# A hybrid block on one core: gate products on GpSimd, early copies for the convolution, and a new split of the last two steps' sums

## The chip, the cores and the metric

The kernel runs on one core of one Trainium2 chip. The metric is the device time of one execution in microseconds (us). Before the change it is 3586.66 us, the median of 3 runs (3583.68 to 3588.65).

## The reference, cut to what matters

The input x has 2 sequences of 2048 rows with 512 columns, all in float32. Four blocks follow each other, each with a layer norm in front and its result added to x.

```python
x = x + attn_a(layernorm(x))    # RWKV time mixing
x = x + ffn(layernorm(x))       # silu(gate) * up, inner width 1376
x = x + mamba(layernorm(x))
x = x + ffn(layernorm(x))

# mamba, inner width 1024, 16 states, 4 taps
x, gate = split(hidden @ in_proj.T)
u = silu(conv(x, 4 taps) + conv_b)
dt_lr, B, C = split(u @ x_proj.T)
delta = softplus(dt_lr @ dt_proj.T + dt_b);  A = -exp(A_log)
h[t] = h[t-1] * exp(delta[t] * A) + (delta[t] * u[t]) * B[t]   # for each of 16 states
y[t] = sum over states of h[t] * C[t]
out = ((y + u * D) * silu(gate)) @ out_proj.T
```

## The kernel before, in words

The 4096 rows are worked on in 16 chunks of 256. A first part does the RWKV block for all chunks. The second part, about which the change is, has a step `i` for each chunk: the Mamba block of chunk `i`, and beside it feed-forward blocks of other chunks (two in steps 0 to 13, where the flag `f1` is set, one in steps 14 and 15). Channels lie on the 128 partitions in 8 tiles `m` of 256 columns (time), and two such tiles are a pair, 128x512. Each engine has its own program, written out by hand, and engines wait for each other by semaphores. An engine works strictly in its program's order.

The opening of a step. TensorE has already computed the input product of the chunk into the PSUM buffers `W[0]` and `W[1]`, at the end of the step before. ScalarE's `taps(k, q)` (lines 950 to 961) copies pair `q` from `W` to `xext`, the buffer with three columns of the chunk before in front of it, and writes the product of the last tap, plus bias, to `U` (line 960, also from `W`). Pairs 0 and 1 are done between the last state copies of the step before (lines 1061 to 1064), pairs 2 and 3 first thing in the step. VectorE's `conv(i, q)` (line 1294) adds the other three taps from `xext`, six instructions for each pair, and ScalarE's `smooth(q)` (line 967) applies silu. TensorE computes half 0 of the gate (`gate(0)`, which overwrites `W[0]` and so waits for the taps of pairs 0 and 1, line 1169), then the projections of `U` pair by pair (lines 1176 and 1180). ScalarE's program there reads: smoothing 0 and 1, silu of gate half 0 (line 980), `skip` 0 and 1 (line 974: `yacc` = `U` times D, where the sums begin), smoothing 2 and 3, `skip` 2 and 3, copy of the low-rank part `dtl` (line 994), copy of B and C to `bcS` (line 997), softplus. `bcS` is stored to HBM and loaded back as `BC`, spread over all partitions, by SyncE's queue (lines 827 and 835). VectorE forms delta and `U` times delta (line 1340), and with the first `BC` row GpSimd begins.

The scan part has 64 rounds `e`, state `n = e // 4` and pair `j = e % 4`. GpSimd's `outer` (line 890) makes `dBu`, ScalarE (line 1033) the exponents in PSUM (`D`), VectorE two scans (line 1348) and the product with C (`times_c`). The sum over states goes to `yacc`: for some pairs by GpSimd from a buffer `prod` (lines 1367 and 903, the last state column being copied by ScalarE, line 1021), for the others by VectorE alone (lines 1356, 1370 and 1379). `pool_pairs` says how many of the four pairs are GpSimd's: three in steps with `f1`, so 48 sums, and two in steps 14 and 15, so 32.

When all sums of chunk `i` are there, `gate_y(i, h)` multiplies half `h` of `yacc` (128x1024) with the gate `sgm` (line 1278). VectorE does it in the next step, behind the tap products of pair 1 and of pair 3. `skip` of the next step overwrites `yacc` and waits for it (line 972), and so does the projection of TensorE with `w_o` (line 1148). For chunk 15 it stands behind the last step (line 1449).

VectorE also has the norm statistics in the opening (lines 1244 to 1254; the root of the variance is GpSimd's, line 872). TensorE's further work in a step is the delta product, gate half 1, the projection of the chunk before, and the feed-forward products (lines 1095 and 1129).

Of the kernel before, what the change touches and what calls it, by code (L numbers as in the profile page):

```python
# [5 lines left out]
ALU = mybir.AluOpType  # L6
ACT = mybir.ActivationFunctionType
# [33 lines left out]
def hybrid_block_kernel(  # L41
# [37 lines left out]
    with ExitStack() as ctx:  # L79
# [688 lines left out]

        def pool_pairs(f1):
            return 3 if f1 else 2  # L770

# [4 lines left out]
        def pool_sums(i):  # L776

            return S * (3 * i - steps_less(i))

        def dve_sums(i):  # L780

            return S * (i + steps_less(i))

# [4 lines left out]
        with nc.Block() as block:  # L788
# [77 lines left out]
            @block.gpsimd  # L866
            def _(pool):
                def root(L):

                    pool.wait_ge(n_veps, L + 1)  # L870
                    pool.wait_ge(n_done, TT * L)
                    nc.gpsimd.tensor_tensor(rstd[:], veps[:], mhalf[:], ALU.pow).then_inc(n_rstd, 1)  # L872

                def step(i, back, f1, more):
                    at = places(f1)
                    if f1:
                        root(norm_no(*early(i)))

                    def outer(e):

                        n, j = divmod(e, 4)
                        slot = n % 3
                        if j == 0:
                            pool.wait_ge(bc_loaded[slot], 16 * ((6 if slot == 0 else 5) * i + n // 3 + 1))
                        if e < 4:
                            pool.wait_ge(m_du, 4 * i + e + 1)
                        else:

                            pool.wait_ge(s_scan, 2 * NE * i + 2 * (e - 3))
                        nc.gpsimd.tensor_tensor(dBu[e % 4][:], U[:, 2 * j:2 * j + 2, :], BC[slot][:, 0:1, :].to_broadcast([P, 2, CH]),  # L890
                                                ALU.mult).then_inc(s_dBu, 1)

                    def add(e):

                        n, j = divmod(e, 4)
                        r = pool_pairs(f1) * n + j
                        pool.wait_ge(s_prod, NE * i + e + 1)
                        if r == 0:
                            pool.wait_ge(m_skip, ME * (i + 1))
                        if n:  # L900
                            pool.wait_ge(s_acc, pool_sums(i) + r - pool_pairs(f1) + 1)
                        y = yacc[:, 2 * j:2 * j + 2, :]
                        nc.gpsimd.tensor_tensor(y, y, prod[r % 2][:], ALU.add).then_inc(s_acc, 1)  # L903

                    for e in range(4):
                        outer(e)
                    for e in range(NE):
                        if e + 4 < NE:
                            outer(e + 4)
                        if e % 4 < pool_pairs(f1):  # L910
                            add(e)
                        if e == F2_STAT:
                            root(norm_no(*late(i)))
                        if more and e == at["m_stat"]:
                            root(norm_no("M", i + 1))

                first_gpsimd(pool, lambda: root(0))
                root(1)
                steps_b(step, pool)
                root(norm_no("F2", NC - 1))  # L920

            @block.scalar
            def _(act):
# [25 lines left out]

                def taps(k, q):  # L950

                    act.wait_ge(m_x, 2 * k + q // 2 + 1)
                    act.wait_ge(m_cc, k + 1)
                    src = W[q // 2]
                    a = 2 * (q % 2)
                    N_.activation(xext[:, 2 * q:2 * q + 2, KC - 1:], src[:, a:a + 2, :], ACT.Copy).then_inc(m_ext, 1)
                    act.wait_ge(s_dBu, NE * k)
                    for h in range(2):
                        m = 2 * q + h
                        N_.activation(U[:, m, :], src[:, a + h, :], ACT.Identity, bias=cb[:, m:m + 1],  # L960
                                      scale=cw[:, m, KC - 1:KC]).then_inc(m_tap, 1)

                def step(i, back, f1, more):
# [17 lines left out]

                    taps(i, 2)
                    taps(i, 3)
                    smooth(0)
# [31 lines left out]
                    def save(e):  # L1016

                        n, j = divmod(e, 4)
                        if j < pool_pairs(f1):
                            act.wait_ge(s_prod, NE * i + e + 1)  # L1020
                            N_.activation(hc[:, n, 2 * j:2 * j + 2], D[:, 2 * j:2 * j + 2, CH - 1], ACT.Copy).then_inc(s_ha, 1)  # L1021

                    for e in range(NE):

                        n, j = divmod(e, 4)
                        if e >= 4:
                            act.wait_ge(s_prod, NE * i + e - 3)
                            save(e - 4)
                            act.wait_ge(s_ha, pool_sums(i) + pool_pairs(f1) * (n - 1) + min(j + 1, pool_pairs(f1)))
                        else:  # L1030
                            act.wait_ge(m_delta, 4 * i + e + 1)
# [16 lines left out]
                        if e == G_LATE:  # L1048
                            gate_silu(1)
                        if f1 and e == F1_EVAC:  # L1050
                            evac(norm_no(*early(i)), SIDE_EARLY)
# [28 lines left out]
                act.wait_ge(x1_stored, 16 * NC)  # L1080
                taps(0, 0)
                taps(0, 1)
                steps_b(step, act)
# [6 lines left out]
            def _(pe):  # L1090
# [70 lines left out]
                def step(i, back, f1, more):  # L1161
# [6 lines left out]

                    pe.wait_ge(m_tap, ME * i + 4)
                    gate(0)  # L1170
# [21 lines left out]
                    if back:  # L1192
                        pe.wait_ge(m_tap, ME * (i + 1))
                        project(i - 1, 0)
# [3 lines left out]
                    if f1:  # L1198
                        E_, L_ = ffn_no(*early(i)), norm_no(*early(i))
                        turn(L_, SIDE_EARLY)  # L1200
                        if back:
                            project(i - 1, 1)
                        else:
                            pe.wait_ge(m_tap, ME)
                        ffn(E_, L_, SIDE_EARLY, (m_res, i), L)
# [26 lines left out]
            def _(dve):  # L1232
# [38 lines left out]

                def gate_y(i, h):

                    dve.wait_ge(s_acc, pool_sums(i + 1))
                    dve.wait_ge(s_prod, NE * (i + 1))
                    dve.wait_ge(m_sg, 2 * (i + 1))
                    g = sgm[i % 2][:, 4 * h:4 * h + 4, :]
                    V.tensor_tensor(g, yacc[:, 4 * h:4 * h + 4, :], g, ALU.mult).then_inc(m_y, 1)  # L1278

                def out_resid(i):  # L1280
# [21 lines left out]
                def step(i, back, f1, more):  # L1302
                    at = places(f1)
                    for h in range(2):
                        conv(i, 2 * h)
                        conv(i, 2 * h + 1)
                        if back:
                            gate_y(i - 1, h)
                    if f1:
# [41 lines left out]
                    def save(e):  # L1351

                        n, j = divmod(e, 4)
                        if j >= pool_pairs(f1):
                            dve.wait_ge(s_scan, 2 * NE * i + 2 * e + 2)
                            V.tensor_copy(hc[:, n, 2 * j:2 * j + 2], D[:, 2 * j:2 * j + 2, CH - 1]).then_inc(s_hd, 1)

                    def times_c(e):

                        n, j = divmod(e, 4)  # L1360
                        h_, r = D[:, 2 * j:2 * j + 2, :], pool_pairs(f1) * n + j
                        c_ = BC[n % 3][:, 1:2, :].to_broadcast([P, 2, CH])
                        dve.wait_ge(bc_loaded[n % 3], 16 * ((6 if n % 3 == 0 else 5) * i + n // 3 + 1))
                        if j < pool_pairs(f1):
                            dve.wait_ge(s_acc, pool_sums(i) + max(r - 1, 0))
                            dve.wait_ge(s_scan, 2 * NE * i + 2 * e + 2)
                            V.tensor_tensor(prod[r % 2][:], h_, c_, ALU.mult).then_inc(s_prod, 1)  # L1367
                        else:
                            dve.wait_ge(s_hd, dve_sums(i) + (4 - pool_pairs(f1)) * n + j - pool_pairs(f1) + 1)
                            V.tensor_tensor(h_, h_, c_, ALU.mult).then_inc(s_hC, 1)  # L1370

                    def add(e):

                        n, j = divmod(e, 4)
                        pair, mine = slice(2 * j, 2 * j + 2), 4 - pool_pairs(f1)
                        dve.wait_ge(m_skip, ME * (i + 1))
                        dve.wait_ge(s_prod, NE * i + e - 3)
                        dve.wait_ge(s_hC, dve_sums(i) + mine * n + j - pool_pairs(f1) + 1)
                        V.tensor_tensor(yacc[:, pair, :], D[:, pair, :], yacc[:, pair, :], ALU.add).then_inc(s_prod, 1)  # L1379

                    for e in range(NE + 4):
# [5 lines left out]
                        if e < NE:  # L1387
                            scan(e, 2 * j + 1)
                        if 2 <= e <= NE + 1 and (e - 2) % 4 >= pool_pairs(f1):
                            add(e - 2)  # L1390
# [56 lines left out]
                steps_b(step, dve)  # L1447
                for h in range(2):
                    gate_y(NC - 1, h)
                out_resid(NC - 1)  # L1450
# [55 lines left out]
```

## Time and profile before

| | |
|---|---|
| median of 3 runs | 3586.66 us |
| profiled execution | 3587.07 us |
| its span | 3585.3 us |
| TensorE busy | 3252.5 us (91%) |
| VectorE busy | 3273.6 us (91%) |
| ScalarE busy | 2451.8 us (68%) |
| GpSimd busy | 2453.0 us (68%) |

Times come from one profiled execution; those in the timelines count from its first instruction. Busy time is the sum of the records of an engine; consecutive records of VectorE overlap by some 0.08 us. PE is TensorE, DVE VectorE, ACT ScalarE, POOL GpSimd. L1294 is line 1294 of the kernel before.

### The profile page before, as it was taken

What the parts mean: (1) busy time and instruction counts of PE and PEld (TensorE: products, weight loads), DVE (VectorE), ACT (ScalarE), POOL (GpSimd) and SP (SyncE); (2) the same over time, 40 slices, a digit from 0 to 9 for tenths busy, and PEclk for the clock granted to TensorE, in tenths of its full rate; (3) what the DMA queues carried; (4) which work ended last, traced back from release to release, by engine and by line L of the source; (5) the groups of instructions that cost most, each with busy time, mean ns of one, the idle gap of its engine ahead of it and who ended that gap; (6) DMA issues with size and microseconds to landing.
All of it is one profiled execution on the core that took longest, in us unless ns stands there. A gap on an engine that the chain in (4) does not pass through costs nothing.

```text
span 3585.3 us, 46171 instructions
## 1 busy us (share of the span) xinstructions
PE 3252.5 (91%) x12672; PEld 2350.0 (66%) x12672; DVE 3273.6 (91%) x6015; ACT 2451.8 (68%) x4760; POOL 2453.0 (68%) x1943
## 2 busy tenths in 40 slices
PE   4889899899999999999999999999999999975738
PEld 4667666676766767676767676767676776753515
DVE  5899884699999999999999999999999999999990
ACT  4777773576767676767677777767677767765640
POOL 0343444396969696969696969696969787866570
PEclk9999999999999999999999999999999999987868
DMA  2122223111111111111111112121211111111110
GB/s 106 59 82 76 80 72 113 57 33 39 42 37 41 39 39 39 40 38 42 39 39 39 47 32 57 25 53 25 53 25 54 28 50 28 51 27 33 26 34 6
DMA packets 119376, 165.35 MB, mean 46 GB/s; under 512 B 8544, under 2 KB 84192, under 8 KB 118624
## 3 DMA queue, kind: packets, MB, share of 16 engines
q1 hardware_dynamic: 119136, 162.63, 16.5%
q8 instruction: 92, 1.51, 0.2%
q14 instruction: 148, 1.21, 0.1%
HBM read 128.39 MB, written 25.69 MB: 43 GB/s over the span
## 4 chain that ended last, share of the span: by engine, by line
POOL 34%; DVE 27%; issue 22%; PE 10%; ACT 4%; DVEq 1%; DMA 1%; POOLq 0%; SPq 0%; ACTq 0%
POOL dBu L890 18%; POOL yacc L903 12%; DVE D L1348 11%; PE W L1095 6%; DVE prod L1367 2%; DVE D L1370 2%; DVE U L1294 1%; DVE dBu L1328 1%; DVE U L1340 1%; PE D L1176 1%; PE D L1180 1%; PE W L1129 1%; DVE delta L1335 1%; ACT L940 1%; POOL NV L301 1%
## 5 line engine op out<-in xcount | busy, mean ns | idle before, releaser
L1348 DVE TENSOR_TENSOR_SCAN D<-D,hc,dBu 128x256 f32<-128x256 f32 x2048 | 1433.2, 736 | 0.0
L890 POOL TENSOR_TENSOR dBu<-U,BC 128x512 f32<-128x512 f32 x1024 | 1294.4, 1275 | 182.4 <-DMA BC<-bc_scratch 145.7
L1033 ACT ACTIVATE D<-delta,A 128x256 f32<-128x256 f32 x2048 | 892.9, 468 | 521.5 <-DVE yacc L1379 491.8
L1095 PE MATMUL W<-nT,wffn 128*128 128x256 f32 x5632 | 1231.3, 381 | 14.4 <-ACT nT L929 14.4
L1095 PEld LDWEIGHTS W<-nT,wffn 128*128 128x128 f32 x5632 | 1062.2, 189 | 190.1 <-ACT nT L929 19.9
L903 POOL TENSOR_TENSOR yacc<-yacc,prod 128x512 f32<-128x512 f32 x736 | 935.7, 1271 | 246.8 <-DVE prod L1367 243.5
L1129 PE MATMUL W<-wffn,hT 128*128 128x512 f32 (+1 forms) x1408 | 617.5, 595 | 13.6 <-DVE hT L1263 13.3
L1095 PE MATMUL W<-nT,win 128*128 128x256 f32 x2048 | 473.1, 393 | 89.8 <-ACT U L960 73.2
L1095 PEld LDWEIGHTS W<-nT,win 128*128 128x128 f32 x2048 | 401.1, 197 | 165.4 <-ACT U L960 79.3
L1367 DVE TENSOR_TENSOR prod<-D,BC 128x512 f32<-128x512 f32 x736 | 491.9, 668 | 0.0
L1129 PEld LDWEIGHTS W<-wffn,hT 128*128 128x128 f32 (+1 forms) x1408 | 263.0, 190 | 333.5 <-issue 307.5
L468 PE MATMUL rvkP<-xnT,wr 128*128 128x256 f32 x1536 | 346.8, 387 | 27.0 <-ACT kk L338 15.6
L468 PEld LDWEIGHTS rvkP<-xnT,wr 128*128 128x128 f32 x1536 | 296.9, 195 | 75.8 <-ACT kk L338 16.4
L1148 PE MATMUL W<-wo,sgm 128*128 128x512 f32 x512 | 227.6, 599 | 62.2 <-DVE sgm L1278 62.2
L1033 ACT ACT_TABLE_LOAD x196 | 251.5, 1283 | 3.5
L940 ACT ACT_TABLE_LOAD x183 | 234.8, 1283 | 3.3
L1021 ACT ACTIVATE hc<-D 128x2 f32<-128x2 f32 x736 | 117.7, 160 | 147.6 <-DVE prod L1367 145.5
L872 POOL TENSOR_TENSOR rstd<-veps,mhalf 128x2 f32<-128x2 f32 x48 | 33.6, 699 | 270.2 <-DVE veps L1249 270.2
L1148 PEld LDWEIGHTS W<-wo,sgm 128*128 128x128 f32 x512 | 97.4, 193 | 174.2 <-issue 173.4
L1379 DVE TENSOR_TENSOR yacc<-D,yacc 128x512 f32<-128x512 f32 x288 | 192.5, 669 | 2.3
L1370 DVE TENSOR_TENSOR D<-D,BC 128x512 f32<-128x512 f32 x288 | 193.0, 670 | 1.5
L1263 DVE TENSOR_TENSOR hT<-nrm,W 128x512 f32<-128x512 f32 x192 | 121.1, 631 | 76.5 <-ACT nrm L940 76.4
(117 smaller groups left out, 3063.2 us busy)
## 6 DMA issues: line engine op xcount, KB each, us to landing
BC<-bc_scratch SPq DMA_DIRECT2D x256, 256.0 KB, 4.6
XM<-x_scratch SPq DMA_DIRECT2D x29, 512.0 KB, 5.1
X<-x_scratch SPq DMA_DIRECT2D x17, 512.0 KB, 3.6
ix<-idx SPq DMA_DIRECT2D x33, 255.0 KB, 2.9
X<-x SPq DMA_DIRECT2D x16, 512.0 KB, 3.4
XR<-x SPq DMA_DIRECT2D x16, 512.0 KB, 3.4
x_scratch<-XR SPq DMA_DIRECT2D x16, 512.0 KB, 3.6
out<-X SPq DMA_DIRECT2D x16, 512.0 KB, 2.8
```

Of the source, the lines that this page charges most:

```text
L468: last = T_.matmul(rvkP[u % 3][:, m % 2, :], wr[:, k, part * H + m * P:part * H + (m + 1) * P], xnT[sf][:, k, :], start=(k == 0), stop=(k ...
L890: nc.gpsimd.tensor_tensor(dBu[e % 4][:], U[:, 2 * j:2 * j + 2, :], BC[slot][:, 0:1, :].to_broadcast([P, 2, CH]), ALU.mult).then_inc(s_dBu, 1)
L903: nc.gpsimd.tensor_tensor(y, y, prod[r % 2][:], ALU.add).then_inc(s_acc, 1)
L940: N_.activation(nrm[0:r[0][1], p % 2, 0:w], W[(side + p) % 2][0:r[0][1], 0:len(r), :].rearrange("p a t -> p (a t)"), ACT.Silu).then_inc(f_ ...
L1033: N_.activation(D[:, m, :], delta[:, m, :], ACT.Exp, scale=A[:, m, n:n + 1]).then_inc(s_dA, 1)
L1095: last = T_.matmul(dst, lhsT, rhs, start=(n == 0), stop=(n == len(terms) - 1))
L1129: return T_.matmul(o[:, t, :], hT[0:r, k, t * P:(t + 1) * P], wd[0:r, k, :], start=(k == 0), stop=(k == MI - 1))
L1148: last = T_.matmul(o[:, t, :], sgm[i % 2][:, k, t * P:(t + 1) * P], wo[:, k, :], start=(k == 0), stop=(k == ME - 1))
L1348: V.tensor_tensor_scan(D[:, m, :], D[:, m, :], dBu[e % 4][:, m % 2, :], hc[:, n, m:m + 1], ALU.mult, ALU.add).then_inc(s_scan, 1)
L1367: V.tensor_tensor(prod[r % 2][:], h_, c_, ALU.mult).then_inc(s_prod, 1)
L1370: V.tensor_tensor(h_, h_, c_, ALU.mult).then_inc(s_hC, 1)
L1379: V.tensor_tensor(yacc[:, pair, :], D[:, pair, :], yacc[:, pair, :], ALU.add).then_inc(s_prod, 1)
```

## The change

Three things change. GpSimd does the gate products, right behind its last sum of a step. The copies to `xext` become a function of their own, `window`; those of pairs 0 and 1 of the next chunk stand behind the exponents of round 62, the taps of all pairs read the copies and not PSUM, and TensorE waits for copies (`m_ext`) and not for taps. In steps 14 and 15 GpSimd has three of four pairs for states with even `n` and two for odd, so 40 sums each.

```diff
-        def pool_pairs(f1):
-            return 3 if f1 else 2
+        def by_pool(f1, e):
+            n, j = divmod(e, 4)
+            return j < (3 if f1 or n % 2 == 0 else 2)
+
+        def upto(f1, e):
+            return sum(by_pool(f1, d) for d in range(e))
...
         def pool_sums(i):
-            return S * (3 * i - steps_less(i))
+            return 3 * S * i - S // 2 * steps_less(i)
 
         def dve_sums(i):
-            return S * (i + steps_less(i))
+            return S * i + S // 2 * steps_less(i)
...
                     def add(e):                                       # GpSimd
                         n, j = divmod(e, 4)
-                        r = pool_pairs(f1) * n + j
+                        r = upto(f1, e)
                         pool.wait_ge(s_prod, NE * i + e + 1)
                         if r == 0:
                             pool.wait_ge(m_skip, ME * (i + 1))
                         if n:
-                            pool.wait_ge(s_acc, pool_sums(i) + r - pool_pairs(f1) + 1)
+                            pool.wait_ge(s_acc, pool_sums(i) + upto(f1, e - 3))
...
+                    def gate_y(h):
+                        pool.wait_ge(s_acc, pool_sums(i + 1))
+                        pool.wait_ge(s_prod, NE * (i + 1))
+                        pool.wait_ge(m_sg, 2 * (i + 1))
+                        g = sgm[i % 2][:, 4 * h:4 * h + 4, :]
+                        nc.gpsimd.tensor_tensor(g, yacc[:, 4 * h:4 * h + 4, :], g, ALU.mult).then_inc(m_y, 1)
...
                     for e in range(NE):
                         if e + 4 < NE:
                             outer(e + 4)
-                        if e % 4 < pool_pairs(f1):
+                        if by_pool(f1, e):
                             add(e)
...
+                    for h in range(2):
+                        gate_y(h)
...
-                def taps(k, q):
+                def window(k, q):                                     # ScalarE
                     act.wait_ge(m_x, 2 * k + q // 2 + 1)
                     act.wait_ge(m_cc, k + 1)
-                    src = W[q // 2]
                     a = 2 * (q % 2)
-                    N_.activation(xext[:, 2 * q:2 * q + 2, KC - 1:], src[:, a:a + 2, :], ACT.Copy).then_inc(m_ext, 1)
+                    N_.activation(xext[:, 2 * q:2 * q + 2, KC - 1:], W[q // 2][:, a:a + 2, :], ACT.Copy).then_inc(m_ext, 1)
+
+                def taps(k, q):
+                    act.wait_ge(m_ext, 4 * k + q + 1)
                     act.wait_ge(s_dBu, NE * k)
-                    for h in range(2):
-                        m = 2 * q + h
-                        N_.activation(U[:, m, :], src[:, a + h, :], ACT.Identity, bias=cb[:, m:m + 1],
+                    for m in (2 * q, 2 * q + 1):
+                        N_.activation(U[:, m, :], xext[:, m, KC - 1:], ACT.Identity, bias=cb[:, m:m + 1],
                                       scale=cw[:, m, KC - 1:KC]).then_inc(m_tap, 1)
...
-                    taps(i, 2)
-                    taps(i, 3)
+                    for q in (2, 3):
+                        window(i, q)
+                        taps(i, q)
...
+                        if more and e == NE - 2:
+                            window(i + 1, 0)
+                            window(i + 1, 1)
...
-                    pe.wait_ge(m_tap, ME * i + 4)                     # TensorE
+                    pe.wait_ge(m_ext, 4 * i + 2)
                     gate(0)
...
                     if back:
-                        pe.wait_ge(m_tap, ME * (i + 1))
+                        pe.wait_ge(m_ext, 4 * (i + 1))
                         project(i - 1, 0)
...
-                def gate_y(i, h):                                     # VectorE
...
-                    for h in range(2):
-                        conv(i, 2 * h)
-                        conv(i, 2 * h + 1)
-                        if back:
-                            gate_y(i - 1, h)
+                    for q in range(ME // 2):
+                        conv(i, q)
...
                     def add(e):
...
+                        dve.wait_ge(s_acc, pool_sums(i) + upto(f1, e - 3))
...
                 steps_b(step, dve)
-                for h in range(2):
-                    gate_y(NC - 1, h)
                 out_resid(NC - 1)
```

VectorE's and ScalarE's state copies, `times_c` and the sums of VectorE ask `by_pool` in the same way for whose pair it is, and their counts use `upto`. The taps in front of step 0 call `window(0, q)` and `taps(0, q)` in turn.

## Rows read from the trace of the kernel before

**Rows 1.** The page, part 4: the chain that ended last, shares by engine.

```profile
POOL 34%; DVE 27%; issue 22%; PE 10%; ACT 4%; DVEq 1%; DMA 1%; POOLq 0%; SPq 0%; ACTq 0%
```

**Rows 2.** Windows: stretch, length, busy us of PE, PEld, DVE, ACT, POOL, clock, DMA.

```profile
1367.80:1396.10 28.30, 28.30 (x113) 20.81 (x112) 24.32 (x56) 20.81 (x40) 4.52 (x4) 0.93 0.11 30
1396.10:1543.20 147.10, 143.38 (x557) 102.31 (x555) 146.21 (x251) 106.82 (x219) 134.78 (x110) 1.00 0.17 42
1545.40:1571.40 26.00, 25.41 (x109) 18.60 (x108) 24.22 (x56) 20.47 (x39) 4.08 (x4) 1.00 0.11 33
1721.00:1748.40 27.40, 27.40 (x112) 20.02 (x111) 24.65 (x57) 20.94 (x40) 4.51 (x4) 0.95 0.10 31
3155.20:3308.90 153.70, 91.92 (x329) 64.67 (x328) 151.04 (x275) 85.93 (x185) 116.41 (x95) 0.78 0.17 30
3339.10:3490.30 151.20, 73.62 (x256) 49.56 (x254) 148.21 (x268) 80.90 (x176) 115.67 (x94) 0.74 0.13 30
```

**Rows 3.** Timeline of VectorE, opening of step 5: start, us, instruction, idle before.

```profile
1545.41 4.83 DVE L1294 SCALAR_TENSOR_TENSOR U<-xext,cw,U 128x256 f32<-128x256 f32 x12
1550.15 1.22 DVE L1278 TENSOR_TENSOR sgm<-yacc,sgm 128x1024 f32<-128x1024 f32 x1
1551.29 4.83 DVE L1294 SCALAR_TENSOR_TENSOR U<-xext,cw,U 128x256 f32<-128x256 f32 x12
1556.04 1.22 DVE L1278 TENSOR_TENSOR sgm<-yacc,sgm 128x1024 f32<-128x1024 f32 x1
```

**Rows 4.** Timeline of ScalarE, end of step 4 and opening of step 5.

```profile
1539.47 0.87 ACT L1033 ACTIVATE D<-delta,A 128x256 f32<-128x256 f32 x2 [2.69 <-DVE yacc L1379]
...
1550.81 1.00 ACT L980 ACTIVATE sgm<-W 128x1024 f32<-128x1024 f32 x1
1551.71 1.69 ACT L974 ACTIVATE yacc<-U,dsk 128x256 f32<-128x256 f32 x4
...
1556.16 0.63 ACT L967 ACTIVATE U<-U 128x512 f32<-128x512 f32 x1 [1.75 <-DVE U L1294]
1557.35 1.70 ACT L974 ACTIVATE yacc<-U,dsk 128x256 f32<-128x256 f32 x4 [0.56 <-DVE sgm L1278]
...
1559.23 0.36 ACT L997 ACTIVATE bcS<-D 32x256 f32<-32x256 f32 x1
```

**Rows 5.** Timeline of TensorE, opening of step 5.

```profile
1543.58 7.17 PE L1095 MATMUL W<-nT,win 128*128 128x256 f32 x32 [2.95 <-ACT U L960]
...
1557.90 1.05 PE L1180 MATMUL D<-U,wx 128*32 128x256 f32 x4
```

**Rows 6.** Timelines of VectorE and of GpSimd, end of the opening of step 5.

```profile
1564.93 0.69 DVE L1340 TENSOR_TENSOR U<-U,delta 128x512 f32<-128x512 f32 x1
...
1568.15 1.67 DVE L1340 TENSOR_TENSOR U<-U,delta 128x512 f32<-128x512 f32 x1
...
1568.02 5.84 POOL L890 TENSOR_TENSOR dBu<-U,BC 128x512 f32<-128x512 f32 x4 [8.29 <-DMA BC<-bc_scratch]
```

**Rows 7.** Line 1254: its durations in ns; one in VectorE's timeline, and GpSimd's there.

```profile
L1254 DVE SCALAR_TENSOR_TENSOR nmr<-mv,rstd x48: 134/968/1210, 569.9 to 3516.7; 128x2 f32<-128x2 f32 x48
...
1690.67 1.11 DVE L1254 SCALAR_TENSOR_TENSOR nmr<-mv,rstd 128x2 f32<-128x2 f32 x1
...
1690.50 1.26 POOL L890 TENSOR_TENSOR dBu<-U,BC 128x512 f32<-128x512 f32 x1
```

**Rows 8.** Line 280, GpSimd, 128x1024: count, least, median and largest ns.

```profile
L280 POOL TENSOR_TENSOR yT<-MX,sg x16: 2345/2358/2372, 127.8 to 606.8; 128x1024 f32<-128x1024 f32 x16
```

**Rows 9.** Timeline of VectorE in the scan part of step 3.

```profile
1353.58 0.67 DVE L1367 TENSOR_TENSOR prod<-D,BC 128x512 f32<-128x512 f32 x1
...
1361.78 0.67 DVE L1367 TENSOR_TENSOR prod<-D,BC 128x512 f32<-128x512 f32 x1
...
1363.67 0.67 DVE L1367 TENSOR_TENSOR prod<-D,BC 128x512 f32<-128x512 f32 x1
```

**Rows 10.** Timeline of VectorE behind the last scan.

```profile
3493.26 2.36 DVE L1278 TENSOR_TENSOR sgm<-yacc,sgm 128x1024 f32<-128x1024 f32 x2
```

More of the change, by code:

```diff
@@ L1018, in save @@
                         n, j = divmod(e, 4)
-                        if j < pool_pairs(f1):
+                        if by_pool(f1, e):
                             act.wait_ge(s_prod, NE * i + e + 1)
@@ L1028, in step @@
                             save(e - 4)
-                            act.wait_ge(s_ha, pool_sums(i) + pool_pairs(f1) * (n - 1) + min(j + 1, pool_pairs(f1)))
+                            act.wait_ge(s_ha, pool_sums(i) + upto(f1, e - 3))
                         else:
@@ L1080, in _ @@
                 act.wait_ge(x1_stored, 16 * NC)
-                taps(0, 0)
-                taps(0, 1)
+                for q in range(2):
+                    window(0, q)
+                    taps(0, q)
                 steps_b(step, act)
@@ L1203, in step @@
                         else:
-                            pe.wait_ge(m_tap, ME)
+                            pe.wait_ge(m_ext, 4)
                         ffn(E_, L_, SIDE_EARLY, (m_res, i), L)
@@ L1270, in resid @@
                                     rows_[:].rearrange("p t d -> p (t d)"), ALU.add).then_inc(done, 1)
-                def gate_y(i, h):
[L1274 to L1278, printed above, removed]
                 def out_resid(i):
@@ L1353, in save @@
                         n, j = divmod(e, 4)
-                        if j >= pool_pairs(f1):
+                        if not by_pool(f1, e):
                             dve.wait_ge(s_scan, 2 * NE * i + 2 * e + 2)
@@ L1360, in times_c @@
                         n, j = divmod(e, 4)
-                        h_, r = D[:, 2 * j:2 * j + 2, :], pool_pairs(f1) * n + j
+                        h_, r = D[:, 2 * j:2 * j + 2, :], upto(f1, e)
                         c_ = BC[n % 3][:, 1:2, :].to_broadcast([P, 2, CH])
                         dve.wait_ge(bc_loaded[n % 3], 16 * ((6 if n % 3 == 0 else 5) * i + n // 3 + 1))
-                        if j < pool_pairs(f1):
+                        if by_pool(f1, e):
                             dve.wait_ge(s_acc, pool_sums(i) + max(r - 1, 0))
@@ L1368, in times_c @@
                         else:
-                            dve.wait_ge(s_hd, dve_sums(i) + (4 - pool_pairs(f1)) * n + j - pool_pairs(f1) + 1)
+                            dve.wait_ge(s_hd, dve_sums(i) + e + 1 - upto(f1, e))
                             V.tensor_tensor(h_, h_, c_, ALU.mult).then_inc(s_hC, 1)
@@ L1374, in add @@
                         n, j = divmod(e, 4)
-                        pair, mine = slice(2 * j, 2 * j + 2), 4 - pool_pairs(f1)
+                        pair = slice(2 * j, 2 * j + 2)
                         dve.wait_ge(m_skip, ME * (i + 1))
                         dve.wait_ge(s_prod, NE * i + e - 3)
-                        dve.wait_ge(s_hC, dve_sums(i) + mine * n + j - pool_pairs(f1) + 1)
+                        dve.wait_ge(s_acc, pool_sums(i) + upto(f1, e - 3))
+                        dve.wait_ge(s_hC, dve_sums(i) + e + 1 - upto(f1, e))
                         V.tensor_tensor(yacc[:, pair, :], D[:, pair, :], yacc[:, pair, :], ALU.add).then_inc(s_prod, 1)
@@ L1388, in step @@
                             scan(e, 2 * j + 1)
-                        if 2 <= e <= NE + 1 and (e - 2) % 4 >= pool_pairs(f1):
+                        if 2 <= e <= NE + 1 and not by_pool(f1, e - 2):
                             add(e - 2)
```

## The prediction

> **What bounds the kernel now.** I read the page's chain first: it is shared by GpSimd and VectorE, TensorE coming far behind [rows 1], so no engine's total decides and the steps have to be read one at a time. The table of windows comes next [rows 2]. A Mamba step has two parts. The scan part of a full step takes 147.1 us, with VectorE's records covering 146.2 of it. The opening, from the first tap product to the first scan, takes 26.0, 27.4 or 28.3 us. Over the 15 openings of steps 1 to 15 there are six of the first length, eight close to the second and one of the third; where it is longer, the granted clock of the window is 0.95 or 0.93 and not 1.00. Step 0's opening has no gate product before it. The last two steps' scan parts take 153.7 and 151.2 us, and VectorE is busy in 151.0 and 148.2 of them: VectorE sets them too.
>
> Third, the timeline of step 5's opening, which is of the short kind. I count from VectorE's first tap product, at 1545.41. Tap products come 0.40 us apart, six for each pair of channel tiles; the four pairs end at 2.5, 4.8, 8.3 and 10.7, because two gate products of 1.2 us stand between and behind them [rows 3]. ScalarE follows [rows 4]: the last smoothing waits for VectorE and starts at 10.75, the skips wait for VectorE's gate product until 11.9, and the row copy bcS ends at 1559.59, or 14.2. GpSimd's first outer product waits for the DMA that this copy starts [rows 6], and the scans follow on it. So the opening's path is tap products, smoothing, TensorE's x-projections, bcS, DMA, outer product. In the longer kinds the product of the gate's first half, started after 2.95 us of waiting for ScalarE's taps [rows 5], runs partly at the lower of TensorE's two levels (1.2 instead of 2.4 GHz), and the x-projections come later by it.
>
> **Part 1: gate products from VectorE to GpSimd.** VectorE loses 2 x 1.2 us a step. If nothing else changed, the tap products would all be done at 24 x 0.40 = 9.6. GpSimd gets two instructions of 128x1024 with both inputs in SBUF; the nearest such row is 2.36 us each [rows 8]. They wait for VectorE's last sum, which ends as the first tap product of the next step starts, so GpSimd issues them some 0.2 us behind that start, just where it sat idle before. That idle time hides 4.7 us of GpSimd only if VectorE isn't hindered, and the trace has no tap product beside a running GpSimd instruction. It has near relatives. The VectorE instruction of line 1254 is of the tap products' operation, two inputs in SBUF: its 48 records run from 0.13 to 1.21 us for two columns, and the one at 1690.67 ends at 1691.78, just after GpSimd's instruction ends at 1691.76 [rows 7]. U<-U,delta, also with two SBUF inputs, takes 0.69 us alone and 1.67 when issued beside GpSimd. And the other way round: four outer products took 5.84 us in that place, where four of 1.26 would be 5.0, so GpSimd waited for VectorE too [rows 6]. I read this as whole instructions taking turns, whichever comes first going first. The Trainium skill says the same under "SBUF — State Buffer", section "Who interferes with whom": a VectorE instruction with two SBUF inputs and a GpSimd one that reads SBUF exclude each other for a whole instruction, issue order deciding who blocks. By that rule, as by the rows, this part is not free; were it only GpSimd's idle time, it would be.
>
> How the turns fall is not shown where VectorE issues without a pause. At 1569.3 GpSimd's second outer product was already issued behind its first, and the waiting VectorE instruction still went between them (it ended at 1569.82, 0.5 us behind the first) [rows 6]. I take the same the other way: the first gate product goes in behind the first tap product, the second behind the next, each holding the tap products for 2.36 us less the 0.15 that their start hides, 4.4 in all. The bounds are 0 (no exclusion) and, at the top, gate products that get no turn until the 24 tap products are over.
>
> With 4.4 us of holding, the pairs end at 6.9, 9.2, 11.6 and 14.0. ScalarE does smoothing 1 until 9.9, the gate's silu of 1.0, skips of 1.7 [rows 4] until 12.5, smoothing 2 until 13.1. TensorE's x-projections of one pair take about 2.05 us (the last ends at 1558.95, 2.16 behind the smoothing) [rows 4, 5]: pair 2 until 15.1, pair 3 until 17.2. bcS ends at 17.5, against 14.2: 3.3 us later, so the opening becomes 29.3 us in place of 26.0. The same applies to the longer kinds, whose late gate product no longer matters: +1.9 and +1.0. Over the openings 6 x 3.3 + 8 x 1.9 + 1.0 = +36 us. VectorE's norm work behind the taps, some 3 us, is done at 17, before the delta product is ready at 17.9. Skips 0 and 1 now wait on GpSimd's first product, skips 2 and 3 on its second; smoothing 2 and 3, the bcS copy and everything of ScalarE are queued behind them. With both products done by 5.4, they wait for nothing. GpSimd's root for the next norm stands behind the products as well, and is not wanted before 15.
>
> In the tail no tap products stand beside them, and TensorE waits for them: 2 x 2.36 in place of VectorE's 2.36 for both [rows 10], +2.4 us.
>
> **Part 2: early windows.** The copies of pairs 0 and 1 go behind the exponents of e = 62, into a ScalarE wait of 2.69 us in front of the last exponents [rows 4]; two copies of 0.6 us fit. The tap instructions then read SBUF and issue the copy no more: 1.0 in place of 1.6 us each, in ScalarE's slack. TensorE no longer waits for the taps, so the gate's first half starts some 2.95 us earlier [rows 5] and at no lower a clock, since the wait in front of it is gone. That by itself would give back the 1.4 and 2.3 us of the longer openings, and it is counted above, in that all openings end alike. In its place TensorE idles some 5 us between that product (done at 2.3) and pair 0's smoothing (7.5). If the clock falls there, pair 0 is projected slower, but more than 1 us of waiting is left before pair 2, so I take 0 for it and keep 2 us an opening as the bound, 30 us in all. Cover gone, i.e. copies that are late, costs at most the old 2.95.
>
> **Part 3: 40 sums in steps 14 and 15.** Eight pairs of each step change from VectorE to GpSimd. Four pairs, of which one is VectorE's own, take 1361.78 - 1353.58 = 8.20 us and a GpSimd pair 1.89, so the own one takes 8.20 - 3 x 1.89 = 2.53 [rows 9]: 0.64 less per moved pair, 8 x 2 x 0.64 = -10.2 us. GpSimd's busy time there is 116 us; 8 x 1.26 more is 126, still within 148. ScalarE gets eight copies of two columns more, and has 70 us free there. If GpSimd's turn of seven instructions per four pairs held VectorE in every second round, half of this would be lost: -5 to -10.
>
> **Sum.** The profiled execution took 3587.1 us. 3587.1 + 36 - 10.2 + 2.4 = 3615.3. The median of the runs shown lies 0.4 lower, so 3615.
>
> **Rivals.**
> A, the opening gets shorter (faster): tap products and GpSimd's products don't hold each other, the former done at 9.6. Smoothing 2 then ends at 8.6, smoothing 3 at 10.2, the x-projections at 12.7, bcS at 13.2, and an opening takes 25.0: 6 x 1.0 + 8 x 2.4 + 3.3 = -28.5; with -10.2 and +2.4 the time is 3551. For it: no tap product in the trace ever met GpSimd. Against it: rows 6 and 7. It decides from 2.4 us of holding downwards: the openings then take 27.4 us, +7.8 in all, which the other two terms just cancel. That is one gate product's holding instead of two.
>
> B, no turn for GpSimd: VectorE's unbroken row keeps it out until 9.6. Then gate product 0 ends at 11.9, skips 0 and 1 at 13.6, smoothing 2 and 3 at 14.8 (they wait in ScalarE's queue), x-projections at 18.3, bcS at 18.7: openings of 30.5 us, +54 us, with the rest 3633; a fallen clock after TensorE's long idle stretch would add up to 2 us each. For it: consecutive VectorE records overlap, so the next is issued before the one ahead ends. Against it: the same holds for GpSimd's in rows 6, and VectorE got its turn.
>
> C, part 3 doesn't do what it says: VectorE waits for GpSimd's sums in the last two steps, and their 10.2 us stay out: 3625. Against it: GpSimd had over 30 us without records there [rows 2].
>
> **Chances.** Forecast 0.56, B 0.20, C 0.07, A 0.13, holding near the 2.4 us at which nothing changes 0.04. A measurement of this kernel can tell 0.2%, 7 us, from no change. So faster 0.13, same 0.04, slower 0.83. The range reaches from 3592 (2.8 us of holding: openings of 27.7 us) to 3642 (B and some lost clock), and leaves out A. The likeliest case alone is 3603 to 3627.
>
> **What will show it.** Right: the tap products of an opening span about 14 us and not 9.6, with single records of 2.5 us and over; GpSimd's two products start at 0.2 and end by 5.5; the first half of the gate follows the input product without a wait; scan parts of steps 14 and 15 near 148.6 and 146.1; an even opening length near 29.3. Tap records all at 0.48 us make it wrong towards A; gate products recorded until 12 to 14 us make it B.

## The result

The changed kernel takes 3623.82 us, the median of 4 runs (3623.67 to 3626.3), against 3586.35 before (4 runs). The ratio is 1.0106 with a 95% interval of 1.0089 to 1.0124: slower by 1.1%, and by more than the 0.2% that can be told from no change. The forecast was 3615 with a range of 3592 to 3642.

The page after has a span of 3622.0 us, 36.7 more than before. Its chain has the same order as in [rows 1], with a little more of GpSimd:

```profile
POOL 37%; DVE 26%; issue 22%; PE 10%; ACT 3%; DVEq 1%; DMA 1%; POOLq 0%; SPq 0%; ACTq 0%
```

The windows answer to [rows 2] (stretch, length, busy us of PE, PEld, DVE, ACT, POOL, clock, DMA): two openings, of steps 2 and 3, the scan parts of steps 14 and 15, and the tail.

```profile
1019.20:1048.70 29.50, 24.18 (x96) 16.55 (x95) 26.58 (x55) 21.18 (x40) 9.47 (x6) 0.94 0.13 29
1197.90:1228.20 30.30, 24.98 (x95) 16.86 (x94) 26.32 (x54) 21.08 (x40) 9.48 (x6) 0.89 0.09 27
3199.10:3347.20 148.10, 96.22 (x341) 68.19 (x340) 145.55 (x259) 87.67 (x194) 125.94 (x103) 0.80 0.16 31
3379.80:3525.00 145.20, 73.02 (x256) 48.96 (x255) 142.73 (x252) 82.06 (x184) 125.24 (x102) 0.75 0.14 31
3525.00:3622.00 97.00, 77.85 (x260) 51.31 (x260) 10.78 (x20) 7.19 (x10) 5.33 (x3) 0.87 0.02 6
```

The 15 openings of steps 1 to 15, each from the first tap product to the first scan, were 401.9 us long together and are 447.7 now: +45.8. The scan parts of steps 14 and 15 were 153.7 and 151.2 and are 148.1 and 145.2: -11.6. The tail was 94.9 and is 97.0: +2.1. These three make +36.3 of the 36.7. Step 0 and all in front of it differ by 0.2 together.

The opening of step 3 on VectorE answers to [rows 3], with GpSimd below it:

```profile
1197.90 13.76 DVE L1309 SCALAR_TENSOR_TENSOR U<-xext,cw,U 128x256 f32<-128x256 f32 x24
1211.59 1.27 DVE L1267 BATCH_NORM_STATS2 bnst<-XM 128x6 f32<-128x512 f32 x2
...
1198.12 4.95 POOL L917 TENSOR_TENSOR sgm<-yacc,sgm 128x1024 f32<-128x1024 f32 x2 [0.48 <-DVE yacc L1392]
```

Without any gate product of its own VectorE is done with the taps 13.8 us after it started, later than the 10.7 of before with both. The line's durations (least, median, largest, in ns) say how:

```profile
L1309 DVE SCALAR_TENSOR_TENSOR U<-xext,cw,U x384: 466/472/2580, 659.6 to 3363.6; 128x256 f32<-128x256 f32 x192
```

All 384 records took 0.47 to 0.49 us before. The page gives a mean of 636 ns now. So (636 - 472) x 384 = 63 us are spread over records that are 2.1 us longer than the rest: thirty, two in each of 15 openings. They are the second and third of each opening, from 0.39 to 2.97 and from 2.89 to 5.44; the first, which started before GpSimd's products, is untouched.

TensorE in the same opening, to be read against [rows 5]:

```profile
1187.78 12.25 PE L1118 MATMUL W<-nT,win 128*128 128x256 f32 x56
...
1205.35 2.05 PE L1199 MATMUL D<-U,wx 128*128 128x256 f32 x4 [5.32 <-ACT U L985]
1207.33 1.92 PE L1203 MATMUL D<-U,wx 128*32 128x256 f32 x4
1209.17 1.82 PE L1199 MATMUL D<-U,wx 128*128 128x256 f32 x4
1210.92 1.05 PE L1203 MATMUL D<-U,wx 128*32 128x256 f32 x4
1211.90 1.13 PE L1199 MATMUL D<-U,wx 128*128 128x256 f32 x4
```

The gate's first half (the last 32 of the 56 matmuls of the first line) follows the input product without a wait and is done at 1200.03, 2.1 us after the first tap product started. Then TensorE waits 5.32 us for the smoothing, and the x-projections behind that wait run at half speed at first: 2.05 us in place of 1.1 for four matmuls. The granted clock is cut to the lower of its two levels there:

```profile
1200.10:1205.30 5.20, 0.00 (x0) 0.00 (x0) 5.20 (x8) 1.56 (x2) 2.97 (x2) 0.85 0.00 0
1205.30:1209.40 4.10, 4.05 (x9) 1.95 (x10) 4.10 (x12) 2.45 (x5) 0.00 (x0) 0.50 0.00 0
```

### The profile page after: what moved, and what is told of

Its sections match the earlier page's. It is cut to its first block, busy times and chain, and to the rows that moved or that the text cites. A ratio compares the mean times of both kernels' runs of the same rounds, so it can differ in the third digit from the quotient of the medians.

```text
span 3622.0 us, 46505 instructions
## 1 busy us (share of the span) xinstructions
PE 3267.9 (90%) x12672; PEld 2350.7 (65%) x12672; DVE 3288.7 (91%) x5951; ACT 2461.2 (68%) x4776; POOL 2551.2 (70%) x1991
## 4 chain that ended last, share of the span: by engine, by line
POOL 37%; DVE 26%; issue 22%; PE 10%; ACT 3%; DVEq 1%; DMA 1%; POOLq 0%; SPq 0%; ACTq 0%
POOL dBu L896 20%; POOL yacc L909 13%; DVE D L1360 10%; PE W L1118 3%; DVE U L1309 3%; PE D L1199 2%; DVE prod L1379 2%; PE D L1203 2%; DVE D L1382 2%; DVE dBu L1340 1%; DVE U L1352 1%; PE W L1152 1%; DVE delta L1347 1%; ACT L956 1%; POOL NV L301 1%
## 5 line engine op out<-in xcount | busy, mean ns | idle before, releaser
L1118 PEld LDWEIGHTS W<-nT,wffn 128*128 128x128 f32 x5632 | 1060.1, 188 | 188.0 <-ACT nT L945 16.1
L909 POOL TENSOR_TENSOR yacc<-yacc,prod 128x512 f32<-128x512 f32 x752 | 955.9, 1271 | 215.9 <-DVE prod L1379 212.3
L1379 DVE TENSOR_TENSOR prod<-D,BC 128x512 f32<-128x512 f32 x752 | 502.1, 668 | 0.0
L1118 PE MATMUL W<-nT,win 128*128 128x256 f32 x2048 | 454.8, 383 | 40.3 <-ACT xext L971 24.3
L1118 PEld LDWEIGHTS W<-nT,win 128*128 128x128 f32 x2048 | 391.8, 192 | 107.0 <-ACT nT L945 27.2
L1309 DVE SCALAR_TENSOR_TENSOR U<-xext,cw,U 128x256 f32<-128x256 f32 x384 | 216.1, 636 | 8.7 <-ACT U L978 8.7
L1392 DVE TENSOR_TENSOR yacc<-D,yacc 128x512 f32<-128x512 f32 x272 | 181.6, 668 | 2.6 <-DVE D L1382 0.5
```

Source lines behind the costliest of these rows:

```text
L1118: last = T_.matmul(dst, lhsT, rhs, start=(n == 0), stop=(n == len(terms) - 1))
L1309: V.scalar_tensor_tensor(U[:, m, :], xext[:, m, k:k + CH], cw[:, m, k:k + 1], U[:, m, :], ALU.mult, ALU.add).then_inc(m_conv, 1)
```

## The experiments

The theory (T): beside each other, the tap products and GpSimd's gate products take turns by whole instructions (the expectations call what they take turns at a port), so each gate product holds one tap product for its length, and on top of that the clock falls in TensorE's new pause, in front of work that is on the path. The rivals: the early windows have no part in the loss and the clock falls on the x-projections without them too (R), there is no exclusion and the loss comes from the windows (N), the waits and ScalarE's queue cost the time and not the length of the products (W). Every run below has its own runs of the kernel before on the same chip, and the ratios are to those. Sums of openings come from each profile's timelines, as above.

**Each part alone, and pairs of parts.**

Gate products to GpSimd alone (e1). In the kernel before:

```diff
                         if more and e == at["m_stat"]:
                             root(norm_no("M", i + 1))
+                    for h in range(2):
+                        gate_y(h)
...
-                    for h in range(2):
-                        conv(i, 2 * h)
-                        conv(i, 2 * h + 1)
-                        if back:
-                            gate_y(i - 1, h)
+                    for q in range(ME // 2):
+                        conv(i, q)
...
-                for h in range(2):
-                    gate_y(NC - 1, h)
```

> Part 1 alone: GpSimd does the gate products, windows and sums as before. Theory T (turns at the port, and on top a lower clock that falls on TensorE's x-projections because the gate's first half now runs before the pause): here the gate's first half still stands behind the taps, so the lower clock falls on it, where TensorE has time. Tap products end at 13.8, bcS at about 17.2 in all openings, openings of 29.1 us, 3587 + 15 x 29.1 - 401.9 + 2.1 = 3622. Rival R (the early windows have no part in the loss, the clock falls on the x-projections anyway): openings as long as in the changed kernel, 29.8 on average, 3635. Rival N (no exclusion, the loss is in the windows): 3587 - 28 + 2 = 3561.

3624.16 us, ratio 1.0098 (1.0081 to 1.0115). Openings: 435.4 us, 29.0 each; bcS ends at 17.3 in all 15. Part 1 alone costs as much as all three parts together. The opening of step 3, window and TensorE:

```profile
1198.50:1227.50 29.00, 27.46 (x111) 19.71 (x110) 26.26 (x54) 20.58 (x39) 9.48 (x6) 0.95 0.10 28
```

```profile
1196.62 8.86 PE L1105 MATMUL W<-nT,win 128*128 128x256 f32 x32 [2.95 <-ACT U L970]
1205.91 1.10 PE L1186 MATMUL D<-U,wx 128*128 128x256 f32 x4 [0.43 <-ACT U L977]
```

The clock falls here too, but on the gate product (8.86 us, where it takes 7.1 at the full level), and TensorE is still there in time for the smoothing. R, which asked for openings of 29.8, and N, which asked for 3561, are out.

Parts 1 and 3 (e2): the changed kernel without the early windows; `taps` copies and reads PSUM again, as before.

```diff
-                    pe.wait_ge(m_ext, 4 * i + 2)
+                    pe.wait_ge(m_tap, ME * i + 4)
...
-                        if more and e == NE - 2:
-                            window(i + 1, 0)
-                            window(i + 1, 1)
```

> Parts 1 and 3, no early windows: the changed kernel with TensorE waiting for the taps again. T: 11.6 us below part 1 alone, some 3611, so faster than the changed kernel by more than 10 us. R: 3624, as the changed kernel.

3614.32 us, ratio 1.0072 (1.0055 to 1.0089); openings 433.7 us. It is 9.8 us below part 1 alone, and 9.5 below the changed kernel, whose openings take 447.7, 14.0 more. So the early windows made the changed kernel slower.

Part 2 alone (e3): the kernel before with `window` and `taps` of the change.

```diff
+                        if more and e == NE - 2:
+                            window(i + 1, 0)
+                            window(i + 1, 1)
...
-                    pe.wait_ge(m_tap, ME * i + 4)
+                    pe.wait_ge(m_ext, 4 * i + 2)
```

> Part 2 alone: gate products on VectorE as before, copies early. T: the first half of the gate starts at -4.9, no wait in front, and the pause of 1.2 us behind it is too short to cost clock, so all openings are like the short kind of before, 25.9 us: 3586 - (401.9 - 15 x 25.9) = 3573. R: the clock falls in as many openings as before, but now on the x-projections: no gain, 3586 or some us more.

3577.82 us, ratio 0.9971 (0.9959 to 0.9982); openings 388.9 us, 25.9 each, as T says. All are like the short kind of before. The pause behind the gate's first half is 1.8 us and not the expected 1.2; the clock fell behind it in one of the 15 openings, that of step 9, whose bcS still ends at 14.2. The total is 5 us above T's number. In the profiled execution 4.3 us lie in front of step 0's first tap product, at 662.2 against 657.9. That point lies between 657.9 and 662.2 in the thirteen profiles, one of each kernel; what moves it stays open.

Parts 2 and 3 (e4): the changed kernel, gate products back on VectorE.

```diff
-                    for h in range(2):
-                        gate_y(h)
...
-                    for q in range(ME // 2):
-                        conv(i, q)
+                    for h in range(2):
+                        conv(i, 2 * h)
+                        conv(i, 2 * h + 1)
+                        if back:
+                            gate_y(i - 1, h)
...
+                for h in range(2):
+                    gate_y(NC - 1, h)
```

> Parts 2 and 3, gate products back on VectorE: the changed kernel without its part 1. T: 3573 - 11.6 = 3561. R: 3575. If the sums of the last two steps bring less without part 1, the difference to part 2 alone is below 11.6.

3567.14 us, ratio 0.9939 (0.9923 to 0.9956); openings 389.8 us, scan parts of steps 14 and 15:

```profile
3145.90:3294.30 148.40, 96.96 (x344) 69.00 (x343) 145.76 (x259) 87.89 (x194) 126.03 (x103) 0.82 0.14 31
3323.30:3469.50 146.20, 74.03 (x257) 49.90 (x255) 142.94 (x252) 82.20 (x184) 125.30 (x102) 0.75 0.13 31
```

The two scan parts are 10.3 us shorter than before, the forecast's 10.2. The total lies 6 us above the expected one, which was worked out from T's number for e3 and carries its 5 us. Two of the three parts are gains, and this version beats the kernel before.

**What the holding is.**

Gate products cut to two columns (e5): waits and order stay, the multiplication with the gate is left out.

```diff
-                        g = sgm[i % 2][:, 4 * h:4 * h + 4, :]
-                        nc.gpsimd.tensor_tensor(g, yacc[:, 4 * h:4 * h + 4, :], g, ALU.mult).then_inc(m_y, 1)
+                        g = sgm[i % 2][:, 4 * h:4 * h + 1, 0:2]
+                        nc.gpsimd.tensor_tensor(g, yacc[:, 4 * h:4 * h + 1, 0:2], g, ALU.mult).then_inc(m_y, 1)
```

> The changed kernel with GpSimd's gate products cut to two columns of one tile: all waits and the order stay, the gate product itself is left out. Theory T (GpSimd's instruction holds the tap products for its own length): tap products all 0.48 us, done at 9.6, bcS at about 13.3, openings of 25.0 us, no lost clock in most, since the pause behind the gate's first half is 1.2 us: 3624 - (447.7 - 375) - 4.6 in the tail = 3546. Rival W (the cost is in the waits and ScalarE's queue behind GpSimd, not in the length of the products): openings above 28 us, 3600 or more.

3545.95 us, ratio 0.9884 (0.9868 to 0.9901); openings 372.9 us. All tap records are short again:

```profile
L1309 DVE SCALAR_TENSOR_TENSOR U<-xext,cw,U x384: 471/477/484, 659.7 to 3290.1; 128x256 f32<-128x256 f32 x192
```

W is out: with every wait in place the cost is gone. The length of the products, with what it does to the clock, is worth 3623.82 - 3545.95 = 78 us.

Four products of half the size (e6):

```diff
-                        g = sgm[i % 2][:, 4 * h:4 * h + 4, :]
+                        for a in (4 * h, 4 * h + 2):
+                            g = sgm[i % 2][:, a:a + 2, :]
+                            last = nc.gpsimd.tensor_tensor(g, yacc[:, a:a + 2, :], g, ALU.mult)
+                        last.then_inc(m_y, 1)
```

> The changed kernel with each gate product cut into two of 128x512, four in all. Turns (T): four tap products in a row wait, each record about 1.4 us in place of two of 2.56; the sum of the holding stays 4.2, tap products end at 13.7, time 3624 within 4. If instead GpSimd keeps the port while it has instructions queued, one tap product shows a record of about 5 us; if VectorE keeps it at some of the borders, GpSimd's four end later than 7 us behind the first tap product.

3625.08 us, ratio 1.0106 (1.0089 to 1.0123); openings 446.2 us.

```profile
L1311 DVE SCALAR_TENSOR_TENSOR U<-xext,cw,U x384: 467/472/1501, 659.7 to 3362.2; 128x256 f32<-128x256 f32 x192
```

```profile
1019.66 5.60 POOL L918 TENSOR_TENSOR sgm<-yacc,sgm 128x512 f32<-128x512 f32 x4 [0.47 <-POOL yacc L909]
```

In this opening, of step 2, tap products 2 to 5 take 1.50, 1.48, 1.48 and 1.48 us (in step 8 it is 3 to 6), with GpSimd's four instructions between them, and the taps end at 13.6. The turns are strict, one instruction each, on both engines. No record of 5 us, and GpSimd's last ends at 5.8.

One input in SBUF (e9), the multiplication with the gate left out:

```diff
-                        nc.gpsimd.tensor_tensor(g, yacc[:, 4 * h:4 * h + 4, :], g, ALU.mult).then_inc(m_y, 1)
+                        nc.gpsimd.tensor_scalar(g, yacc[:, 4 * h:4 * h + 4, :], 1.0, None, ALU.mult).then_inc(m_y, 1)
```

> The changed kernel with GpSimd's two gate products replaced by a product of yacc with 1.0, 128x1024, one input in SBUF; the multiplication with the gate is left out. If GpSimd's reading of SBUF is what excludes the tap products, whatever the number of its inputs, they are held for its shorter length: 1.05 us alone by the like instruction of the first part, so about 0.8 each, tap products end at 11.2, bcS at 14.9, openings of 26.7 us: 3574. If only two inputs on both sides exclude each other: tap products end at 9.6, 3548.

3574.75 us, ratio 0.9958 (0.9943 to 0.9973); openings 397.3 us, the taps end at 11.1. In each opening the second and the seventh tap product are held.

```profile
L1309 DVE SCALAR_TENSOR_TENSOR U<-xext,cw,U x384: 469/472/1259, 659.8 to 3315.0; 128x256 f32<-128x256 f32 x192
```

```profile
L917 POOL TENSOR_SCALAR sgm<-yacc x32: 2769/2784/2880, 840.4 to 3482.5; 128x1024 f32<-128x1024 f32 x32
```

The holding is the expected one, 0.79 us each. That the total is too is in part luck: the openings are 3 us shorter than 15 times 26.7, and the tail, for which 2.6 us less than in the changed kernel were expected, takes 97.9 us. The record of GpSimd isn't: I had expected 1.05 us. It is 2.78, in the tail too, where nothing else runs beside it, and in the other 2.0 us it holds nobody: taps 3 to 6 run at 0.47 us beside it. Why this form takes longer than the one with two constants in the first part (1.05 us) stays open.

No input (e10): a memset of the same size, the multiplication left out.

```diff
-                        nc.gpsimd.tensor_tensor(g, yacc[:, 4 * h:4 * h + 4, :], g, ALU.mult).then_inc(m_y, 1)
+                        nc.gpsimd.memset(g, 0.5).then_inc(m_y, 1)
```

> The changed kernel with the gate products replaced by GpSimd memsets of the same 128x1024, no input; the product is left out. If the exclusion is of reads: tap products all at 0.48 us and done at 9.6, openings of 25.0 us, 3548. If writing is enough: two long tap records as in the changed kernel, and more than 3570.

3550.62 us, ratio 0.9893 (0.9873 to 0.9912); openings 373.5 us, taps done at 9.6.

```profile
L1309 DVE SCALAR_TENSOR_TENSOR U<-xext,cw,U x384: 474/477/485, 659.4 to 3292.1; 128x256 f32<-128x256 f32 x192
```

A GpSimd instruction that only writes holds no tap product here; those that read do, already with one input.

**What the clock costs.**

The gate's first two chains computed twice (e7), more work for TensorE in its pause:

```diff
-                        for m in range(4 * h, 4 * h + 4):
+                        for m in [0, 1] * (1 - h) + list(range(4 * h, 4 * h + 4)):
```

> The changed kernel, TensorE computing the first two of the four chains of the gate's first half twice (3.5 us of the same products more, in its pause). T with lost clock: the pause shrinks from 5.3 to 1.8 us, the clock stays up in all or most openings, bcS ends at 17.3 and openings take 29.1 us: 3624 - (447.7 - 436.5) = 3613, more TensorE work and less time. Rival (the lower clock costs nothing, the unevenness of the openings comes from the DMA): 3624 or more.

3618.31 us, ratio 1.009 (1.0073 to 1.0107), 5.5 us below the changed kernel. The two were timed apart, against 3587.56 and 3586.35 for the kernel before, so the openings are the safer witness: 435.6 us, 12.1 less than in the changed kernel and as in e1. The rival, that the lower clock costs nothing, is out. TensorE in step 5's opening, where the clock stays up:

```profile
1566.27 1.10 PE L1199 MATMUL D<-U,wx 128*128 128x256 f32 x4 [1.88 <-ACT U L985]
1567.30 1.05 PE L1203 MATMUL D<-U,wx 128*32 128x256 f32 x4
```

What was not foreseen: step 0's opening became 2.6 us longer (34.7 for 32.1), since its gate product stands on the path. With it the openings account for 9.5 us less, and the total fell by 5.5 of the 11 expected; the rest stays open. In five of the openings the clock fell nevertheless, later and for less long; the copy dtl came 0.3 us late there.

**Past the changed kernel.**

The last skip behind bcS (e8), from e4:

```diff
                     skip(2)
-                    skip(3)
...
                     N_.activation(bcS[0:2 * S, :], D[0:2 * S, 6, :], ACT.Copy).then_inc(m_bcS, 1)
+                    skip(3)
```

> Windows and sums with gate products on VectorE, as before, and ScalarE's skip of pair 3 moved behind the copies dtl and bcS. bcS is no more queued behind all four skips: it follows the last x-projection, ends at 13.9 in place of 14.2, and openings become 0.3 us shorter: 3567 - 4 = 3563. Rival: the softplus behind it gets later by as much as the skip takes, 0.9 us, and sets the first scan: 3567 or some us more.

3560.15 us, ratio 0.9926 (0.9909 to 0.9943); openings 384.5 us, 5.3 less than in e4. bcS ends at 13.95. The softplus starts at 16.1, as in e4, so its rival is out.

Both gate products behind all taps, and three skips behind bcS (e11), from e4:

```diff
-                    for h in range(2):
-                        conv(i, 2 * h)
-                        conv(i, 2 * h + 1)
-                        if back:
-                            gate_y(i - 1, h)
+                    for q in range(ME // 2):
+                        conv(i, q)
+                    if back:
+                        for h in range(2):
+                            gate_y(i - 1, h)
...
+                    smooth(2)
+                    smooth(3)
                     skip(0)
-                    skip(1)
-                    smooth(2)
-                    smooth(3)
-                    skip(2)
-                    skip(3)
...
                     N_.activation(bcS[0:2 * S, :], D[0:2 * S, 6, :], ACT.Copy).then_inc(m_bcS, 1)
+                    for j in (1, 2, 3):
+                        skip(j)
```

> Windows and sums, gate products on VectorE but both behind the last tap product, and on ScalarE smoothings 2 and 3 before any skip, skips 1 to 3 behind bcS. Tap products then end at 9.6, smoothing 3 at 10.2, x-projections at 12.3, bcS at 12.7 against 13.95 with only the last skip late: openings up to 1.0 us shorter, 3560 - 15 = 3545 at best. Rival: three skips (2.6 us) now stand in front of the softplus table load, the softplus starts at 16.6 in place of 16.1 and takes the place of the DMA as what comes last: 3560, no gain, or some us more.

3559.09 us, ratio 0.9916 (0.9899 to 0.9932); openings 380.4 us, 4.1 less than in e8. bcS does end at 12.8, 1.1 earlier, but the softplus starts only at 16.5, right behind its table, as the rival had it (step 2, first tap product at 1018.61):

```profile
1033.83 1.28 ACT L1007 ACT_TABLE_LOAD   x1
1035.13 0.63 ACT L1012 ACTIVATE dBu<-dBu 128x512 f32<-128x512 f32 x1
```

So of 1.1 us for each opening 0.3 came through; the total doesn't differ from e8's by more than the intervals. Both are 0.7 to 0.8% faster than the kernel before.

## Why the forecast came out as it did

The direction, the exclusion, the term of part 3 and the tail held. One step failed, the clock's. Its 12 us show as 9 in the total in part because a smaller error, in the opening's own length, lay the other way.

- Part 1, the exclusion. The forecast took 4.4 us of holding, the first product behind the first tap, the second behind the next, taps done at 6.9, 9.2, 11.6 and 14.0. Measured: held records in exactly these places, taps done at 6.6, 9.0, 11.4 and 13.8. A product of 2.36 us alone holds 2.10. [rows 6] and [rows 7] decided this: the single instance with GpSimd's second instruction already issued told how turns fall. That VectorE's side obeys the same turns was an assumption, and e6 shows it. The Trainium skill says under "SBUF — State Buffer", section "Who interferes with whom", that a VectorE instruction with two SBUF inputs contends with a GpSimd one that reads SBUF and not with one that only writes it. The traces agree: the gate products held tap products, and the memset of e10 held none.
- The chain behind: ScalarE's gate silu, skips and smoothing 2, then two pairs on TensorE, bcS at 17.5. Without loss of clock (e1) bcS ends at 17.3 and the opening takes 29.0, where the forecast had 29.3.
- Part 2, and this is the step that failed: "If the clock falls there, pair 0 is projected slower, but more than 1 us of waiting is left before pair 2, so I take 0 for it". In the changed kernel the clock was at the lower level behind the pause in all 15 openings, in nine of them for longer than in the other six (the two windows of openings above, clock 0.89 and 0.94, are one of each). In step 3 the projections of pair 0 took 3.9 us in place of 2.05 and the first of pair 1 were slow too, which is more than the wait of 0.91 in front of pair 2 could take up. The term is 447.7 - 435.4 = 12.3 us against e1, 0.8 an opening (14.0 against e2), where 0 was taken and 30 kept as the bound. The forecast's openings were +36 and are +45.8: 12.3 for the clock, -4.1 because an opening without its loss is 29.0 and not 29.3, and +1.6 because the openings of before, taken by three rows, came to 403.5 and are 401.9. With -1.4 and -0.3 from the other two terms below, that is the 8 us between the forecast's +28.2 and the +36.3 of the three terms.
- The forecast saw that the early windows would take the clock's dip from the gate product (where it cost 1.4 or 2.3 us in nine openings of before) and, with the sentence above, took 0 for where it goes. With VectorE's own gate products the pause is 1.8 us and the windows are a gain of 10 us (e3; 13.0 by the openings). With GpSimd's the pause is 5.3, and the windows are a loss of 10 (e2 against the changed kernel; 14.0 by the openings).
- Part 3: -10.2 forecast, -11.6 and -10.3 measured (changed kernel, e4). Rival C is out.
- The tail: +2.4 forecast, +2.1 measured. In e1 and e2, which have the same two products there, it is +1.0 and +0.4, so a part of the agreement is luck.
- Rival A named 3551 for no exclusion; e5 and e10, which have none, gave 3546 and 3551, and their openings are 24.9 on average, for the 25.0 worked out. Where A says that openings of 27.4 us add 7.8 us in all, its own numbers give 6 x 1.4 - 0.9 = 7.5; nothing rests on it. Rival B, GpSimd kept out, is out by the record of GpSimd, which ends at 5.2.

## What to carry to other kernels

Idle time of GpSimd is not free by itself: before moving work there, list what VectorE issues in that stretch. Here the tap products, with two SBUF inputs, were held for 2.10 of the 2.36 us of each moved product, so count nearly its full length as lost if VectorE is on the path. A wait that is taken away in front of one TensorE product can come back behind it, and with it the clock's dip, as in 15 of 15 openings of the changed kernel; look at what stands behind the new pause. Parts of a change are worth timing alone: here two parts that gain 10 us each without part 1 went in together with a part that costs 36, and beside it one of them, the windows, costs 10 as well.

## What the runs showed of the hardware

- Turns are strict and go by instruction on both sides, even where each engine has its next instruction issued before the one ahead ends: with two products of 128x1024 (2.10 us held each) and with four of 128x512 (1.01 us each).
- The holding goes with GpSimd's reading and not with its record: 2.10 of 2.36 us with two inputs, 0.79 of 2.78 with one (e9), 0 of 0.95 with none (e10).
- More TensorE work made openings shorter: with 3.5 us of repeated products in the pause the 15 openings took 435.6 us, without them 447.7.
